# Down product of a transformer layer: seven block products in place of eight, with operands prepared in the up phase

### What does this kernel compute?

```python
def fwht(x):  # over the last axis of 8192, scaled by 1/sqrt(n)
    ...
up_gate = jnp.einsum('bsd,hd->bsh', x, W1)
up_lin = jnp.einsum('bsd,hd->bsh', x, W3)
hidden = jax.nn.silu(up_gate) * up_lin
hidden = fwht(hidden)
out = jnp.einsum('bsh,dh->bsd', hidden, W2)
...
x = x + _layernorm(_L0_attn_ref(_layernorm(x, axis=-1), ...), axis=-1)
x = x + _layernorm(_L0_ffn_ref(_layernorm(x, axis=-1), L0_ffn_W1, L0_ffn_W2, L0_ffn_W3), axis=-1)
```

### What was edited?

The down product becomes a seven-product block scheme over pairs of 16 x 2 hidden tiles, 2 row halves and 2 column halves. Weight operands are prepared in the up phase: each of 32 slabs `w2b[k]` of 4096 columns is loaded with a cast, four differences are formed (`slab_sums`), and the results go to DRAM in bf16 (`wp`, `wq`). Two of the seven products (`E1`, `F2`) take raw weights, cast from float32 in their own phase. The hidden operands are formed on VectorE (`first_quarters`, `last_quarters` and two loops), and partial results stay on chip (`K1`, `K17`, `G21`, `C12`), so `od` is gone. The ring of `uraw` has two buffers for three, each loaded in four quarters, and `parts` forms the block sums in four operations for eight.

```diff
+SLABS = [[] for w in range(NF)]
+for k in range(32):
+    SLABS[[w for w in range(1, 30) for z in range(2 if w in (8, 16, 24) else 1)][k]].append(k)
+SLAB_STEP = [w for k in range(32) for w in range(NF) if k in SLABS[w]]
+
+NU = 16
+RING = 7
+OPS = ("E1", "F2", "d", "c", "b", "e", "a")
+TAIL = (4, 4, 4, 4, 4, 4, 8)
+FRESH = (True, True, True, False, False, True, True)
...
-    uring = [at(f"uraw{i}", 8192, BF16, 16 * i) for i in range(3)]
-    uraw = [at("ufirst", 8192, BF16, 190)] + [uring[f % 3] for f in range(1, NF)]
...
+    uring = [at(f"uraw{i}", 8192, BF16, 16 * i) for i in range(2)]
+    uraw = [at("ufirst", 8192, BF16, 190)] + [uring[f % 2] for f in range(1, NF)]
...
+    slab = [at(f"slab{i}", 4096, BF16, 76 + 8 * i) for i in range(2)]
+    slabn = [at(f"slabn{i}", 2048, BF16, 92 + 4 * i) for i in range(2)]
...
+                def load_slab(k):
+                    if k >= 2:
+                        e.wait_ge(s_ps[k % 2], 32 * (k // 2))
+                    e.dma_start(out=slab[k % 2][:, :], in_=w2b[k]).then_inc(s_pl[k % 2], 16)
...
-                    if f == 1:
-                        e.wait_ge(s_om, 32)
-                    elif f >= 4:
-                        e.wait_ge(s_um, FM * (f - 2))
-                    e.dma_start(out=uraw[f][:, :], in_=w13[f]).then_inc(s_ur[f % 3], 16)
...
+                    if f + 2 < NF:
+                        e.wait_ge(s_uS, 4 * f + 4)
+                        e.wait_ge(s_um, FM * f + 2)
+                        up_part(f + 2, 0)
+                    for k in SLABS[f - 1]:
+                        if k + 2 < 32:
+                            load_slab(k + 2)
+                    if f + 2 < NF:
+                        e.wait_ge(s_um, FM * f + 4)
+                        up_part(f + 2, 1)
+                        e.wait_ge(s_um, FM * f + 8)
+                        up_part(f + 2, 2)
+                        e.wait_ge(s_um, FM * f + 14)
+                        up_part(f + 2, 3)
...
+                for p in range(7):
+                    for u in range(NU):
+                        t, i, before = unit_buffer(p, u)
+                        if p == 0:
+                            if u == 4:
+                                e.wait_ge(s_um, FM * NF)
+                            if u >= RING:
+                                unit_used(e, 0, u - RING)
+                        elif p == 6 and u >= 8:
+                            if u == 8:
+                                e.wait_ge(s_dm, 40)
+                            if u >= 13:
+                                unit_used(e, 6, u - 12)
+                        else:
+                            unit_used(e, *divmod(p * NU + u - RING, NU))
+                        lo = {"E1": 0, "c": 1024, "e": 2048, "d": 3072, "F2": 3072, "a": 0, "b": 1024}[OPS[p]]
+                        src = w2b if OPS[p] in ("E1", "F2") else (wq if OPS[p] in "ab" else wp)
+                        e.dma_start(out=t.ap().rearrange("p (k n) -> p k n", k=2),
+                                    in_=src[2 * u:2 * u + 2, :, lo:lo + 1024].rearrange("k p n -> p k n")).then_inc(s_bl[i], 16)
...
+                    for c in SLABS[w]:
+                        e.wait_ge(s_pp, 4 * c + 4)
+                        e.dma_start(out=wq[c], in_=slabn[c % 2][:, :]).then_inc(s_ps[c % 2], 16)
+                        e.dma_start(out=wp[c, :, 1024:4096], in_=slab[c % 2][:, 1024:4096]).then_inc(s_ps[c % 2], 16)
...
+                def down_unit(p, u, banks):
+                    t = unit_buffer(p, u)[0]
+                    unit_landed(e, p, u)
+                    for kk in range(2):
+                        k = 2 * u + kk
+                        left_ready(p, k)
+                        for b in banks:
+                            if k == 0:
+                                bank_free(p, b)
+                            last = e.matmul(bank(b), rows_of(p, k, b // 2), t[:, kk * 1024 + (b % 2) * 512:kk * 1024 + (b % 2) * 512 + 512],
+                                            start=FRESH[p] and k == 0, stop=(k == 31), skip_group_check=not FRESH[p])
+                    return last
+
+                for p in range(7):
+                    for u in range(NU - TAIL[p]):
+                        if p == 0 and u < 4:
+                            down_unit(0, u, range(4))
+                            if u == 1:
+                                hadamard(NF - 1)
+                            if u == 3:
+                                for v in range(4):
+                                    down_unit(0, v, range(4, 8)).then_inc(s_du, 1)
                         else:
...
+                            down_unit(p, u, range(8)).then_inc(s_du, 1)
+                    for b in range(8):
+                        for u in range(NU - TAIL[p], NU):
+                            last = down_unit(p, u, (b,))
+                        last.then_inc(s_dm, 1)
...
+                def parts(f):
+
                     if f >= 2:
                         e.wait_ge(s_um, FM * (f - 1))
...
+                    a = [uraw[f][:, q * 2048:(q + 1) * 2048] for q in range(4)]
+                    c = [uS[f % 2][:, q * 2048:(q + 1) * 2048] for q in range(3)]
+                    up_weights(e, f, 2)
+                    up_weights(e, f, 3)
+                    e.tensor_tensor(c[0], a[2], a[3], ALU.add).then_inc(s_uS, 1)
+                    up_weights(e, f, 0)
+                    e.wait_ge(s_uS, 4 * f + 1)
+                    e.tensor_tensor(c[1], c[0], a[0], ALU.subtract).then_inc(s_uS, 1)
+                    e.tensor_tensor(a[2], a[0], a[2], ALU.subtract).then_inc(s_uS, 1)
+                    up_weights(e, f, 1)
+                    e.wait_ge(s_uS, 4 * f + 2)
+                    e.tensor_tensor(c[2], a[1], c[1], ALU.subtract).then_inc(s_uS, 1)
...
+                def slab_sums(k):
+
+                    t, n = slab[k % 2], slabn[k % 2]
+                    e.wait_ge(s_pl[k % 2], 16 * (k // 2 + 1))
+                    if k >= 2:
+                        e.wait_ge(s_ps[k % 2], 32 * (k // 2))
+                    e.tensor_tensor(n[:, :], t[:, 0:2048], t[:, 2048:4096], ALU.subtract).then_inc(s_pp, 1)
+                    e.wait_ge(s_pp, 4 * k + 1)
+                    e.tensor_tensor(t[:, 2048:3072], t[:, 2048:3072], t[:, 3072:4096], ALU.subtract).then_inc(s_pp, 1)
+                    e.tensor_tensor(t[:, 1024:2048], t[:, 1024:2048], t[:, 0:1024], ALU.subtract).then_inc(s_pp, 1)
+                    e.wait_ge(s_pp, 4 * k + 2)
+                    e.tensor_tensor(t[:, 3072:4096], t[:, 0:1024], t[:, 3072:4096], ALU.subtract).then_inc(s_pp, 1)
+
+                def first_quarters(s):
+
+                    reloaded(e, ("x", s, 0))
+                    reloaded(e, ("x", s, 1))
+                    a, b = (stages[2 * s + u].ap().rearrange("p (h n) -> p h n", h=2) for u in range(2))
+                    e.tensor_tensor(x_both(s, 0), a, b, ALU.add).then_inc(s_xq, 1)
+                    e.tensor_tensor(x_both(s, 1), a, b, ALU.subtract).then_inc(s_xq, 1)
+
+                def last_quarters(s):
+
+                    reloaded(e, ("h", s, 0))
+                    e.wait_ge(s_s3, 8)
+                    if s > 0:
+                        e.wait_ge(s_aq, 2 * s)
+                    e.tensor_tensor(A2[2 * s + 1][:, :], second[s][:, :], third[s][:, :], ALU.subtract).then_inc(s_aq, 1)
+                    e.wait_ge(s_aq, 2 * s + 1)
+                    e.tensor_tensor(A2[2 * s][:, :], second[s][:, :], third[s][:, :], ALU.add).then_inc(s_aq, 1)
+                    for u in (1, 0):
+                        t = A2[2 * s + u].ap().rearrange("p (h n) -> p h n", h=2)
+                        e.wait_ge(s_aq, 2 * s + 2 - u)
+                        e.scalar_tensor_tensor(t, x_both(s, u), -0.5, t, ALU.mult, ALU.add).then_inc(s_yy, 1)
+                    for z, u in enumerate((1, 0)):
+                        t = x_pair(1, s)[:, u * 512:u * 512 + 512]
+                        e.wait_ge(s_yy, 2 * s + 1 + z)
+                        e.tensor_tensor(t, A2[2 * s + u][:, 512:1024], t, ALU.add).then_inc(s_s1, 1)
+                    e.wait_ge(s_s1, 2 * s + 2)
+                    e.wait_ge(s_dm, 8)
+                    e.tensor_tensor(x_pair(0, s), x_pair(1, s), x_pair(0, s), ALU.subtract).then_inc(s_s2, 1)
+
+                def bank_out(p, b):
+
+                    cols = slice(b * 512, b * 512 + 512)
+                    e.wait_ge(s_dm, 8 * p + b + 1)
+                    if p == 1:
+                        e.wait_ge(s_de, b + 1)
+                        e.tensor_tensor(K17[:, cols], bank(b), K1[:, cols], ALU.add).then_inc(s_de, 1)
+                    elif p == 2:
+                        e.wait_ge(s_de, 8 + b + 1)
+                        e.tensor_tensor(G21[:, cols], bank(b), K17[:, cols], ALU.add).then_inc(s_de, 1)
+                    elif p == 3:
+                        e.tensor_tensor(K17[:, cols], bank(b), K17[:, cols], ALU.add).then_inc(s_de, 1)
+                    elif p == 4:
```

(152 more changed lines are left out.)

387 lines of the change are left out of this document (154 added, 233 removed).

### What did one profiled run look like?

How to read it: one execution, slowest core, us unless ns; L and a number is a source line. 1 busy time by engine, 2 the same in 40 slices (tenths; PEclk the granted TensorE clock), 3 DMA queues, 4 the chain that set the end, 5 groups by cost and what they waited for, 6 DMA issues and landing times.

```text
span 2837.2 us, 45781 instructions; the slowest of 8 cores (2822.3 to 2837.2 us)
## 1 busy us (share of the span) xinstructions
PE 2747.4 (97%) x14944; PEld 1428.9 (50%) x14944; DVE 1690.3 (60%) x2465; ACT 1095.5 (39%) x1654; POOL 70.0 (2%) x132
## 2 busy tenths in 40 slices
PE   5999999999999999999999899999999999999997
PEld 5566766766854444444344344444444444444443
DVE  5546456455356667666667665675765667443444
ACT  3322323222278888888933333332233331000003
POOL 0000000000000000000100000000000000000000
PEclk9999999999999999999999999999999999999998
DMA  8977787766333554232455645686654655745457
GB/s 209 227 148 176 161 188 201 223 182 194 124 94 91 126 112 116 75 96 73 141 154 152 123 79 95 125 149 112 120 116 80 147 119 175 154 84 115 82 135 259
DMA packets 75522, 392.12 MB, mean 138 GB/s; under 512 B 9376, under 2 KB 9376, under 8 KB 50080
## 3 DMA queue, kind: packets, MB, share of 16 engines
q0 software_dynamic: 19200, 178.79, 35.5%
q1 hardware_dynamic: 56096, 210.41, 22.5%
HBM read 462.51 MB, written 96.53 MB: 197 GB/s over the span
## 4 chain that ended last, share of the span: by engine, by line
PE 88%; DMA 5%; DVE 3%; ACT 2%; issue 1%; DVEq 0%; SPq 0%; ACTq 0%; POOLq 0%
PE ps L874 27%; PE ps L677 21%; PE ps L949 14%; PE ps L742 7%; PE ps L809 7%; PE ps L781 6%; PE ps L836 4%; DMA raw<-wkb 1%; DMA wk_bf<-raw 1%; ACT P L1076 1%; PE ps L621 1%; DMA xe<-x_all 1%; PE ps L884 1%; PE ps L641 1%; DMA yb<-yd 1%
## 5 line engine op out<-in xcount | busy, mean ns | idle before, releaser
L1076 ACT ACTIVATE P<-ps 128x1024 bf16<-128x1024 f32 x512 | 518.4, 1027 | 89.4 <-PE ps L742 62.6
L874 PE MATMUL ps<-YB,uraw 128*128 128x512 bf16 x1488 | 331.3, 379 | 0.0
L809 PE MATMUL ps<-P,VB 128*128 128x512 bf16 x1024 | 301.7, 379 | 1.9 <-DVE Oun L1371 1.1
L1137 ACT COPY us<-ps 128x512 f32<-128x512 f32 x192 | 112.5, 587 | 446.9 <-PE ps L874 446.9
L1032 ACT COPY sc<-ps 128x256 f32<-128x256 f32 (+1 forms) x258 | 112.5, 437 | 425.7 <-PE ps L677 389.5
L1397 DVE TENSOR_TENSOR R<-P,P 128x1024 bf16<-128x1024 bf16 x256 | 176.3, 690 | 150.9 <-ACT P L1076 143.6
L1537 DVE TENSOR_TENSOR us<-ps,us 128x512 f32<-128x512 f32 x192 | 130.9, 689 | 208.8 <-ACT us L1137 112.5
L874 PE MATMUL ps<-YT,uS 128*128 128x512 bf16 x1024 | 234.0, 382 | 3.0 <-DVE YT L1457 3.0
L874 PEld LDWEIGHTS ps<-YB,uraw 128*128 128x128 bf16 x1488 | 145.6, 98 | 175.6
L742 PE MATMUL ps<-QT,km 128*128 128x512 bf16 x768 | 228.1, 379 | 5.4 <-ACT P L1076 4.1
L949 PE MATMUL ps<-comb,hs 128*128 128x512 bf16 x896 | 223.1, 379 | 1.3 <-ACT hs L1127 1.3
(11 more groups left out here) (167 smaller groups left out, 3968.2 us busy)
## 6 DMA issues: line engine op xcount, KB each, us to landing
uraw<-w POOLq DMA_DIRECT2D x31, 2048.0 KB, 16.5
xf<-x_all SPq DMA_DIRECT2D x28, 1024.0 KB, 9.8
draw<-w2b POOLq DMA_DIRECT2D x13, 2048.0 KB, 14.5
raw<-wvb POOLq DMA_DIRECT2D x11, 2048.0 KB, 17.3
vd<-stg SPq DMA_DIRECT2D x16, 1024.0 KB, 16.9
VB<-vd SPq DMA_DIRECT2D x16, 1024.0 KB, 9.3
raw<-wkb POOLq DMA_DIRECT2D x6, 2048.0 KB, 20.1
kd<-stg SPq DMA_DIRECT2D x12, 1024.0 KB, 12.8
```

The source lines that it names most:

```text
L809: last = e.matmul(bank(4 + hh), VB[h % 2][:, t * 128:(t + 1) * 128], P[m % 4][:, hh * 512:(hh + 1) * 512], start=(t == 0), stop=(t == TAU ...
L874: last = e.matmul(bank(b), left, token_part(p, YB, YT, kj, 0, 512), start=(p in ("P1", "P2", "P7") and kj == 0), stop=(kj == 7), skip_grou ...
L1076: e.activation(P[m % 4][:, :], ps[m % 2][:, :], AF.Exp, bias=EXP_SHIFT, scale=EXP_SCALE).then_inc(s_exp, 1)
```

### What were the times without the change?

| | us |
|---|---|
| time, median of 2 runs | 3081.63 |
| the 2 runs | 3324.78, 2838.48 |
| the profiled execution's own time | 2839.13 |
| its span, slowest core | 2837.2 |
| TensorE busy (PE) | 2747.4, 97% |
| VectorE busy (DVE) | 1690.3, 60% |
| ScalarE busy (ACT) | 1095.5, 39% |
| DMA, software queue (casts) | 178.79 MB, 35.5% of 16 engines |
| DMA, hardware queue | 210.41 MB, 22.5% of 16 engines |

### Faster or slower?

New time over old: 1.0214, so slower.

The changed kernel takes 2907.92 us in the median of 11 runs against 2840.97 us (10 runs) of the kernel before. The ratio is 1.0214, with a 95% interval of 1.0200 to 1.0227: slower by 2.1%, where 2796 us had been forecast. The profiled execution took 2896.36 us.

The account below looks back on a forecast made before the run. TensorE was taken to bound the kernel where the change acts, with the DMA engines the closer limit off that path. Sum: 2837 - 55 (matmuls) + 7 (up phase) + 10 (down product's start) - 3 (end) = 2796 us, range 2772 to 2858.

Parts of the forecast that it names:

- The saving of 256 matmuls, 55 us: Down product: 2048 matmuls of 512 columns become 1792; 256 at 0.215 us each save 55 us.
- VectorE keeps room with the slab sums: Up phase: one slab's sums add some 3.3 us per 25 us fold to VectorE's 16.8 us busy, leaving room.
- Up phase, 7 us, 0 to 15: Up phase: DMA share 0.85 to 0.9, last operand quarter due within some 8 us; 7 us lost, 0 to 15.
- the way to the other side: Up phase: DMA saturates, each of some 29 folds gets its quarter 4 us late; 116 us lost, about 2900 us.
- Start of the down product, 10 us: Down product's start: 512 KB casts due every 3.4 us, beside reloads and VectorE's butterflies; 10 us more waiting.
- The end, 3 us back: Kernel's end: of 22.5 us waiting for a row load, 3 come back as four rows finish earlier, no sums reloaded.

### Why was the prediction wrong?

The main cause of the slowdown is the weight slabs' traffic in the up phase: 32 cast loads of 1 MB and stores of 1.25 MB for each bring the DMA engines to a share of 0.95 over 700 us, and TensorE starts the down product 56 us later than before. With all but two slabs left out, and the down product reading as many bytes from elsewhere in DRAM, the ratio to the kernel before is 1.0037 (0.9998 to 1.0076) where the changed kernel has 1.0214. With all the traffic and none of VectorE's slab sums, 44 of 62 us of the delay remained. The full saving of 55 us in matmuls is otherwise spent at two places of the down product itself, 41 us and 26 us.

- **The saving of 256 matmuls, 55 us: right.** The middle of the down product runs at the old 465 matmuls in 100 us, and with its operands in time the last six products take 332 us against 330 by count.
- **VectorE keeps room with the slab sums: half right.** It is busy 67 to 76 us of 100. But with the sums left out and all transfers kept the up phase became 19 us shorter, so the room was worth something as soon as operands came late.
- **Up phase, 7 us, 0 to 15: the step that failed.** The DMA share had been put at 0.85 to 0.9, from 0.46 for a fold that only loads its operand, 0.23 for a slab's load and 0.16 for its stores. The slab's part was right: the mean share over 700 us is 0.56 with two slabs and 0.95 with all. The base was wrong. The stores of hidden tiles were not in it, and the 500 us window of the kernel before had shown 0.64. Worse was the inference from one 25 us window at 0.89 with no wait: it had a whole operand in reserve in a ring of three. From the third fold on, the last quarter of an operand has 7 to 12 us to land. With two slabs it takes 6.4 us in the median. With all slabs it takes 9 to 12 us in most folds and 15 to 22 in ten, which lie where hidden tiles are stored or just behind. VectorE waits 129 us for it in 25 folds, in program order ahead of the sums that empty TensorE's banks, and 98 of the 129 us fall into the three stretches with these stores. The cost is 56 to 62 us, not 7. Each fold late by 4 us had been named as the way to the other side, at 116 us; it came, at half that size and not in each fold.
- **The share is not the cause by itself.** With the slab sums left out and all transfers kept, TensorE held its full pace for 200 us at shares of 0.93 and 0.96, and for 100 us at 1.01. Of VectorE's 115 us of waits in that run, 102 fell where the hidden tiles are stored. There the changed kernel's trace shows a chain: two hidden stores (15.79 and 14.40 us) which SyncE waits for before it issues a slab's store, that store (14.03 us), which GpSimd waits for before it loads the next slab, and the operand's quarters queued behind, which go out together, the last landing in 21.57 us. Whether slab stores issued from elsewhere would break the chain was not tested.
- **The ring of two alone is not the cause; the order of the loads has a part.** With two slabs and the same ring the wait for the operand is 5.1 us. With the slab's load behind the operand's quarters, same bytes, the operand's wait fell from 129.1 to 44.6 us, but the slab came late (95.9 us of waits), and the kernel took 50 us more. A ring of three beside the slabs was not tried.
- **Start of the down product, 10 us: right mechanism, wrong size.** The first product takes 96 us for 55 us of matmuls. Each cast of 512 KB had been put at 2.9 us of DMA time, which fitted into 3.4 us of matmuls, with the reloads of hidden tiles as an afterthought. Together they do not fit: shares of 1.05, reloads of 256 KB at 14.5 us. With bf16 operands in place of the cast ones the product took 76 us, and TensorE's wait for the sums of reloaded tiles fell from 33.9 to 14.7 us.
- **The rest of the down product: not foreseen, 26 us** (10 to 21 on the other cores). One signal, the end of the fifth product, lets go five operand loads and 3 MB of y rows. The operands took 24.4 us to land. With the rows held back they took 11.9, and the six products took 332 us, not 356.
- **The end, 3 us back: did not come.** From the last matmul to the end it is 19.2 us before and after. Rows held back lengthen it to 35 us.

With all but two slabs left out, the first product read in bf16 and the rows of y held back, the time is 0.9946 (0.9908 to 0.9984) of the kernel before. That kernel leaves out the preparation of 30 of 32 slabs, so it is not a usable one; it shows that the seven products take less time where their transfers fit. What keeps the end at 30 us there was not settled.

On the traffic itself: in 800 us of the up phase the trace has 91.25 MB of casts, written from float32 and so read at twice that size, and 56.11 MB of other transfers. That is 298 GB/s of reads and stores in DRAM by that count. The Trainium skill, "HBM Reference", section "Specifications (TRN2)", gives an effective 358 GB/s per core; the trace agrees as far as it goes, with 298 GB/s beside a DMA share of 0.93. The Trainium skill, "DMA: Bandwidth & Descriptors", section "Rules for kernel authors", says that spreading transfers over issuing engines brings no bandwidth, since all run on the same 16 DMA engines; by that rule loads issued by GpSimd slow transfers issued by SyncE, and the trace agrees: with GpSimd's cast loads made plain and half as large, SyncE's reloads landed in 9.5 us and not in 14.5.

### What carries over to other kernels?

Before work is moved to an earlier, quieter stage, add up all transfers of that stage at the time they take there, old ones too, and compare the landing time in its busiest folds, not in an average one, with the slack of the nearest wait. A high share did no harm here until an old burst of stores came on top. Where an engine in program order waits for a load, work behind it that frees TensorE's banks waits as well. Follow also what each issuing engine waits for, since a store that waits can hold back a load of another engine. Moving one load back in the order only made another one late. Look also for one signal that lets go several large loads together, and spread what an experiment reads in place of left-out data.

### What did the runs show of the hardware that had not been expected?

- Reading the same 2 MB region of DRAM over and over made 512 KB loads land in 13.0 us in the median (core 5; 13.6 on core 7) against 4.4 us for loads spread over the whole array (core 7), and 5.6 us for loads spread over 16 MB of another array (core 2; 5.3 on core 7). The mechanism was not looked into.
- Taking away the cast of one stream, and with it half of its bytes, shortened another stream's plain loads too: reloads of 256 KB fell from 14.5 to 9.5 us.
- Without the slab sums TensorE ran without a gap for 100 us beside a DMA share of 1.01, so a full share in a window is no sign of a wait.
- With gaps of some microseconds between products, the mean granted clock of a 25 us window fell to 0.86, and to 0.65 and 0.71 in two windows of 20 us in the last product: stretches at the lower level, 1.2 GHz, between others at 2.4. From 1600 to 2300 us the mean is 0.98. TensorE is busy for 661.62 us there and passes 3013 matmuls, 0.220 us each against 0.216 at full clock, so by my estimate the clock cost some 12 us of these 700 and the standing 38.
